# Four buffers for the last group's tiles and four sets for the combination, in a kernel of attention and routed experts

## The diff under test

The last group's second parts go to four places in `s_hl[0]`, and its turned tiles to four places in `s_hl[1]` and `xT_out`; the waits that guarded the single buffers are kept for the other group only. In the post slots, the splits of its tiles stand one slot apart, and the turns and projections three apart, so that a tile's projection stands behind the turn of the next tile. The combination gets four sets of `y_got` and `c_work`, in weight buffers that are no longer used. The combinations of the group before the last stand nine slots apart in place of twelve, and those of the last group four apart, from four slots ahead of the post slots on.

```diff
         if g in BY_PE:
-            at = experts_at + 4 * j if g == XG else place["post", 0, 0] + 1 + 6 * j
-            O_SPLIT.append(at + 1)
+            at = experts_at + 4 * j if g == XG else place["post", 0, 0] + 3 * j
+            O_SPLIT.append(at + 1 if g == XG else place["post", 0, 0] + 1 + j)
             O_TURN.append(at + 4)
-            O_PROJECT.append(at + 7)
+            O_PROJECT.append(at + (7 if g == XG else 8))
...
-    C_AT = [base[XG + 1] + 20 + 13 * t if t < EARLY else O_SPLIT[t] + 8 if t // GT in BY_PE else
-            base[t // GT + 1] + 34 + 12 * (t % GT) for t in range(NT)]
+    C_AT = [base[XG + 1] + 20 + 13 * t if t < EARLY else place["post", 0, 0] - 4 + 4 * (t % GT) if t // GT == NG - 1
+            else base[t // GT + 1] + 34 + (9 if t // GT == NG - 2 else 12) * (t % GT) for t in range(NT)]
...
-        c_work = [sb(f"c_work{i}", [P, 2 * D], F32) for i in range(2)]
...
-        o_rest, oT = o_hl[0][:, 1, :], cut(flat(o_hl[1], BF16), 0, [2 * IC, P])
+        def o_rest_of(t):
+            return cut(flat(s_hl[0], BF16), t % GT, [INNER]) if t // GT == NG - 1 else o_hl[0][:, 1, :]
+
+        def oT_of(t):
+            last = cut(flat((s_hl[1], xT_out)[t % GT // 2], BF16), t % 2, [2 * IC, P])
+            return last if t // GT == NG - 1 else cut(flat(o_hl[1], BF16), 0, [2 * IC, P])
...
-        y_got = [cut(flat(w1_lo[0], F32), i, [TOP_K, D]) for i in range(2)]
+        y_got = [cut(flat(buf, F32), i, [TOP_K, D]) for buf in (w1_lo[0], w1_hi[0]) for i in range(2)]
+        c_work = [cut(flat(buf, F32), i, [2 * D]) for buf in (w1_hi[1], w2_hl[0]) for i in range(2)]
...
                     act.wait_ge(o_turned, by_pe(t_id) + 1)
-                    act.wait_ge(o_projected, t_id)
-                    for i in range(2):
-                        act.wait_ge(o_stored[i], 16 * ((t_id - by_pe(t_id)) // 2))
+                    if g == XG:
+                        act.wait_ge(o_projected, t_id)
+                        for i in range(2):
+                            act.wait_ge(o_stored[i], 16 * ((t_id - by_pe(t_id)) // 2))
...
                 if g in BY_PE:
-                    dve.wait_ge(o_turned, by_pe(t_id))
-                    for i in range(2):
-                        dve.wait_ge(o_stored[i], 16 * (u // 2))
-                    rest = o_rest
+                    if g == XG:
+                        dve.wait_ge(o_turned, by_pe(t_id))
+                        for i in range(2):
+                            dve.wait_ge(o_stored[i], 16 * (u // 2))
+                    rest = o_rest_of(t_id)
...
             def combine(t_id):
                 i = C_SEQ[t_id]
-                f, w = c_work[i % 2][:, 0:D], c_work[i % 2][:, D:2 * D]
+                f, w = c_work[i % 4][:, 0:D], c_work[i % 4][:, D:2 * D]
                 yield from clock.at(C_AT[t_id] + 8)
-                act.wait_ge(y_gathered[i % 2], 16 * TOP_K * (i // 2 + 1))
+                act.wait_ge(y_gathered[i % 4], 16 * TOP_K * (i // 4 + 1))
                 act.wait_ge(routed, N_ROUTE["all"])
-                act.wait_ge(c_times, i - 1)
+                act.wait_ge(c_times, i - 3)
...
                 yield from clock.at(C_AT[t_id])
-                pool.wait_ge(f_both, i - 1)
+                pool.wait_ge(f_both, i - 3)
```

More of the change, by code:

```diff
@@ L396, in build_program @@
         c_loaded = [sem(f"c_loaded{i}") for i in range(2)]
-        y_gathered = [sem(f"y_gathered{i}") for i in range(2)]
+        y_gathered = [sem(f"y_gathered{i}") for i in range(4)]
         x_copied = sem("x_copied")
@@ L588, in project_out @@
                 if g in BY_PE:
-                    turned = oT
+                    turned = oT_of(t_id)
                     yield from clock.at(O_TURN[t_id])
@@ L600, in project_out @@
                             cols = slice(c * P, (c + 1) * P)
-                            part = o_rest[:, cols] if k else att_top[g % 2][:, j, cols, 1]
+                            part = o_rest_of(t_id)[:, cols] if k else att_top[g % 2][:, j, cols, 1]
                             t = nc.tensor.transpose(view[:, (k * IC + c) * P:(k * IC + c + 1) * P], part,
@@ L827, in project_out @@
                     act.wait_ge(o_turned, by_pe(t_id) + 1)
-                    act.wait_ge(o_projected, t_id)
-                    for i in range(2):
-                        act.wait_ge(o_stored[i], 16 * ((t_id - by_pe(t_id)) // 2))
-                    cast(oT, where["oT", t_id].bitcast(BF16).rearrange(
+                    if g == XG:
+                        act.wait_ge(o_projected, t_id)
+                        for i in range(2):
+                            act.wait_ge(o_stored[i], 16 * ((t_id - by_pe(t_id)) // 2))
+                    cast(oT_of(t_id), where["oT", t_id].bitcast(BF16).rearrange(
                         "p (k c) -> p k c", k=2 * IC)).then_inc(oT_copied, 1)
@@ L842, in combine @@
                 i = C_SEQ[t_id]
-                f, w = c_work[i % 2][:, 0:D], c_work[i % 2][:, D:2 * D]
+                f, w = c_work[i % 4][:, 0:D], c_work[i % 4][:, D:2 * D]
                 yield from clock.at(C_AT[t_id] + 8)
-                act.wait_ge(y_gathered[i % 2], 16 * TOP_K * (i // 2 + 1))
+                act.wait_ge(y_gathered[i % 4], 16 * TOP_K * (i // 4 + 1))
                 act.wait_ge(routed, N_ROUTE["all"])
-                act.wait_ge(c_times, i - 1)
-                nc.scalar.activation(f, y_got[i % 2][:, 0, :], ACT.Copy,
+                act.wait_ge(c_times, i - 3)
+                nc.scalar.activation(f, y_got[i % 4][:, 0, :], ACT.Copy,
                                      scale=gate[0][:, t_id:t_id + 1]).then_inc(f_first, 1)
@@ L1173, in combine @@
                 dve.wait_ge(f_first, i + 1)
-                nc.vector.scalar_tensor_tensor(out=f, in0=y_got[i % 2][:, 1, :], scalar=gate[1][:, t_id:t_id + 1],
+                nc.vector.scalar_tensor_tensor(out=f, in0=y_got[i % 4][:, 1, :], scalar=gate[1][:, t_id:t_id + 1],
                                                in1=f, op0=ALU.mult, op1=ALU.add).then_inc(f_both, 1)
@@ L1317, in combine @@
                     nc.gpsimd.indirect_dma_start(
-                        y_got[i % 2][:, k, :], None, expert_rows,
-                        bass.IndirectOffsetOnAxis(gather_from[k][:, t_id:t_id + 1], 0)).then_inc(y_gathered[i % 2], 16)
+                        y_got[i % 4][:, k, :], None, expert_rows,
+                        bass.IndirectOffsetOnAxis(gather_from[k][:, t_id:t_id + 1], 0)).then_inc(y_gathered[i % 4], 16)
                 yield from clock.at(C_AT[t_id] + 15)
```

## The program it belongs to

```python
xn = _layernorm(x)
# s: attention, 8 heads of 64, one key and value head for all
q = l2norm((layer_norm(xn, norm_g) @ Wq) per head) * 4     # k the same, from Wkv
attn = softmax(q @ k.T);  o = attn @ v
s = layer_norm(o.reshape(b, n, 512) @ Wout, out_norm_g)
# g: eight experts, each row goes to two of them, 2560 rows an expert
h = gelu(xg @ w1 + b1);  y = h @ w2 + b2                   # per expert
g = silu(gate0 * y[row0] + gate1 * y[row1])                # per row: the combination
out = x + s * g
```

## The kernel as it stood

| what | value |
|---|---|
| median of 3 runs | 2748.58 us (2746.44 to 2753.82) |
| profiled execution, its own time | 2748.97 us |
| profiled execution, span | 2747.2 us |
| TensorE busy | 2609.3 us (95%) |
| VectorE busy | 2010.7 us (73%) |
| ScalarE busy | 1713.5 us (62%) |
| GpSimd busy | 700.3 us (25%) |
| mean granted TensorE clock | 0.984 |
| granted clock in the last of 40 slices | 0.7 |
| gathers of expert rows by GpSimd | 128, mean 1648 ns of the engine each |

### Its profile

One profiled execution on the slowest core, in us unless ns is written; L12 is line 12 of the kernel. 1 busy time (PEld: TensorE's weight loads), 2 busy tenths in 40 slices (PEclk: granted clock), 3 DMA queues, 4 the chain that ended last, 5 costly groups with the idle time before them and its releaser, 6 DMA issues. The chain is left out here.

```text
span 2747.2 us, 86870 instructions
## 1 busy us (share of the span) xinstructions
PE 2609.3 (95%) x38404; PEld 1765.5 (64%) x38469; DVE 2010.7 (73%) x3013; ACT 1713.5 (62%) x2259; POOL 700.3 (25%) x492
## 2 busy tenths in 40 slices
PE   4999999998899999999999999999999999999995
PEld 3566666665566656666666666676666666666664
DVE  5899999999887963334434434339999999999995
ACT  6777767756665664445545545537767767777663
POOL 3111121112888400000000000002343445444313
PEclk8999999999999999999999999999999999999997
DMA  3366565323665322332323322111344434334312
GB/s 104 87 140 140 134 144 144 88 60 95 183 163 157 94 53 72 98 87 78 100 76 90 98 58 79 47 45 43 77 80 103 79 81 95 74 72 92 64 47 37
DMA packets 405417, 251.34 MB, mean 91 GB/s; under 512 B 291432, under 2 KB 369200, under 8 KB 404784
## 3 DMA queue, kind: packets, MB, share of 16 engines
q1 hardware_dynamic: 383536, 203.82, 29.4%
q0 software_dynamic: 21504, 41.96, 7.1%
HBM read 65.32 MB, written 121.63 MB: 68 GB/s over the span
## 5 line engine op out<-in xcount | busy, mean ns | idle before, releaser
L1212 DVE TENSOR_TENSOR arena<-arena 128x1024 bf16<-128x1024 f32 (+1 forms) x1032 | 1216.4, 1211 | 101.0 <-ACT arena L861 97.5
L861 ACT ACTIVATE arena<-pair 128x1024 f32<-128x1024 f32 (+1 forms) x1032 | 1011.5, 1017 | 396.6 <-PE pair L641 392.9
L641 PE MATMUL pair<-qT,kT 64*128 64x512 f16 x6144 | 773.1, 380 | 45.1 <-ACT arena L861 41.6
L660 PEld LDWEIGHTS bank<-vhl,arena 128*128 128x128 bf16 x8192 | 544.6, 99 | 184.1 <-issue 176.9
L660 PE MATMUL bank<-vhl,arena 128*128 128x65 bf16 x8192 | 649.7, 193 | 0.2 <-issue 0.2
L662 PE MATMUL bank<-vhl,arena 128*128 128x64 bf16 x8192 | 647.0, 195 | 0.0
L662 PEld LDWEIGHTS bank<-vhl,arena 128*128 128x128 bf16 x8192 | 548.1, 97 | 7.3
L641 PEld LDWEIGHTS pair<-qT,kT 64*128 64x128 f16 x6144 | 254.8, 94 | 341.9 <-ACT arena L861 81.2
L1261 POOL TENSOR_TENSOR q_small<-q_small,minus_half 128x8 f32<-128x8 f32 x64 | 142.3, 2224 | 1278.5 <-DVE q_small L1119 1278.0
L868 ACT ACTIVATE h_f<-pair,b1T 128x512 f32<-128x512 f32 x320 | 219.0, 684 | 377.2 <-PE pair L685 376.7
L699 PE MATMUL bank<-w_hl,arena 128*128 128x256 bf16 x3840 | 426.9, 273 | 0.4
(11 more groups left out here) (191 smaller groups left out, 1793.8 us busy)
## 6 DMA issues: line engine op xcount, KB each, us to landing
routed_rows<-h_f SPq DMA_DIRECT2D x80, 256.0 KB, 2.9
expert_rows<-att SPq DMA_DIRECT2D x40, 512.0 KB, 2.9
raw<-in_L_ffn_w SPq DMA_DIRECT2D x32, 512.0 KB, 4.1
q_rows<-qhl SPq DMA_DIRECT2D x60, 256.0 KB
o_rows<-o_hl SPq DMA_DIRECT2D x56, 256.0 KB, 2.5
xn_rows<-s_hl SPq DMA_DIRECT2D x16, 512.0 KB, 3.3
out<-in_L_attn_x SPq DMA_DIRECT2D x16, 512.0 KB, 4.2
out<-w_lo POOLq DMA_DIRECT2D x64, 128.0 KB, 3.3
```

Of the source, the lines that this page charges most:

```text
L641: t = nc.tensor.matmul(into, kT[g // BG % 2][rows, k_part, keys], qT[g % 2][rows, h // 2 * 2 + q_part, :], start=(k_part + q_part == 0), s ...
L660: nc.tensor.matmul(bank[:, at:at + DH + 1], p_top[:, s, cols, 1], V[:, kb, 0:DH + 1], start=(kb == 0 and qb == 0), stop=False, skip_group_ ...
L861: nc.scalar.activation(p_f32[:, n % NP, columns(n)], pairs[n % 2][:, columns(n)], ACT.Exp).then_inc(exped, 1)
L1212: nc.vector.tensor_tensor(p_lo[:, n % NP, c], p_f32[:, n % NP, c], p_top[:, n % NP, c, 1], ALU.subtract).then_inc(lowed, 1)
```

## Measured

Run time stayed within half a per cent, down by 0.49%.

| what | before | after |
|---|---|---|
| median of eight runs, us | 2754.11 | 2740.68 |
| range of the runs, us | 2746.44 to 2756.22 | 2734.09 to 2743.24 |
| ratio, 95% interval | | 0.9951 (0.9940 to 0.9962) |
| profiled execution, its own time, us | 2748.97 | 2734.09 |
| profiled execution, span, us | 2747.2 | 2732.3 |

The kernel became faster by 0.49%, 13.4 us by the medians (10.5 to 16.5 by the interval). The median of before was 2748.58 us in its first three runs and 2754.11 over all eight, so times are compared here by the ratio, and traces by the tail, the stretch from the last division to the end of the span. The tail lost 14.2 us.

A forecast was written before the change was run, and what follows sets the result against it. The prediction took TensorE to bound the tail at 3.81 us a tile; its steps ended at 2732.1 us, 15.1 less than 2747.2, and 2748.6 - 15 gave 2733 us, 0.57% less, with a range of 2726 to 2740 us.

The forecast's parts named there:

- the ring: Tail after the attention: split, turn, cast, projection, statistics, then next split, 6.82 us a tile; four buffers free the splits from waiting.
- The pace of the tail: Last group's four tiles: TensorE sets the pace, turn 1.05 plus projection 2.76, 3.81 us a tile.
- its way to no gain: Tail: VectorE waits on GpSimd's tight list 3 us more per tile, attention's last steps delayed 1 us; time 2746 us.
- the sum: Tail: from division done at 2704.9 us through the four tiles and the store to 2732.1, 15.1 us less than 2747.2.
- the last statistics: Tail: four projections and two more turns, 13.1 us, lead to 2721.1; the statistics then end at 2722.4 us.
- 2.8 us from there to the last product: End of tail, all gathers issued: third tile's product, fourth tile's addition, tanh and two products, some 2.8 us, to 2725.2.
- the store and its landing: End of the program, after the last product: adds 6.85 us, reaching 2732.1 us.
- a saving of 3 us more: Tail with fewer gaps: if TensorE keeps a higher clock, some 3 us more are saved, until GpSimd's gathers set the pace.
- The moved combination work: Some 2 us of VectorE and ScalarE work goes under the attention and may cost 0.5 us there.

## Review

### Why the prediction came near in size by luck, was wrong in its pace, and missed its range

**What the time came from.** The main cause of the gain is the interleaved order of the last group's four tiles. Before, each tile was one turn of a ring of 6.82 us: split, turn, cast, projection, statistics, and only then the next split. With the old order put back into the changed kernel, the four buffers and four sets kept and the last combinations six slots apart in place of four, the period was 6.82 us again and the tail after the last division 38.0 us, against 28.1 us in the changed kernel and 42.3 us before. So 9.9 us of the tail's 14.2 hang on the order, and 4.3 us on the rest of the change, which is the earlier place of the combinations and the sets that they use. The forecast said that the single buffers and the list order of VectorE held the ring and that the change would break it, and it broke. Of the two, the list order alone is enough to hold it: with four buffers in the old order the period didn't move. The interleaved order with the single buffers wasn't tried, so it isn't shown that the buffers are needed. Four sets for the combination aren't: with two, and the last tile's gathers and combination two slots further back, the tail was 27.2 us.

**The pace of the tail.** The forecast said that TensorE would set it, with 1.05 us for a turn and 2.76 us for a projection, 3.81 us a tile. That step failed in both halves. Those durations were taken from a stretch with a granted clock of 0.50; in the changed kernel, where TensorE's gaps were under 1.6 us up to the third projection, the clock stayed at 1.00 up to 2718 us, and the first three projections took 1.47 to 1.49 us. That wasn't assured: in the kernel with two sets, with gaps of the same size, the clock was at 0.50 for the first projection (2.77 us). The Trainium skill, "TensorE: Matmul & The Clock Gate", section "Wait — 56ns, not 53.3ns?", gives 107 ns from start to start for 128 columns at the lower clock and 56 ns at the higher. The traces are close to both: four turns of 128 columns took 0.40 us at 0.50 (2712.62 to 2713.02, before), 100 ns each, and 0.22 us at 1.00 (2705.07 to 2705.29, after), 55 ns each. And the pace was set by GpSimd: its gathers, each about 1 us of the engine and 0.3 us of issue, stood in its queue ahead of the first tile's reciprocal root, VectorE waited 4.60 us for it, ScalarE's fourth cast waited behind VectorE, and TensorE idled 4.88 us and ran its last projection in 2.64 us. With the last four tiles' gathers moved up in GpSimd's list, all but the last two ahead of the tail, and nothing else changed, the tail fell by 6.1 us to 22.0 and every projection took 1.47 us. The forecast had named this mechanism, a tight list on GpSimd on which VectorE waits, but only as its way to no gain, with 3 us for every tile; it came as one wait of 4.60 us for the first tile.

**Why the sum still fitted.** By luck: two errors cancelled. Four projections and four turns took about 9.5 us of TensorE where the forecast had 15.2, and the wait for the root, with TensorE's idling of 4.88 us that it caused, took about as much back. The forecast had the last statistics end at 2722.4; the last normalisation ended at 2722.17. It had 2.8 us from there to the last product and 6.85 us for the store and its landing; measured were 2.9 (to 2725.06) and 6.94 us (2725.36 to 2732.3). Between the two lie 0.30 us from the end of the product to the store's issue, before (2740.05 to 2740.35) as after, which the sum left out. It named the higher clock as a saving of 3 us more, until the gathers set the pace; the clock held for three projections of four, but the gathers were the limit from the start.

**The moved combination work.** It was said to cost 0.5 us under the attention. The attention ended at 2704.86 us before and at 2704.20 after, but over six traces of almost the same code ahead of the tail that moment lay between 2704.2 and 2710.4, so half a microsecond can't be read.

**The range.** Measured were 2740.68 us, 0.68 us over a range that ended at 2740. As a ratio the forecast was 2733 / 2748.58 = 0.9943, inside the measured 0.9940 to 0.9962. What failed is the base: 2748.58 us was the median of three runs, and the same kernel had 2754.11 over eight runs and 2756.88 beside the experiments. With 2754.11 in its place, the same 15 us less make 2739 us, inside the range. No term of the sum was for the spread of the kernel before. The tail of the profiled runs, -14.2 us, came within 1 us of the forecast 15.1, by the same luck.

**Left open.** How much of the gain is the higher clock alone wasn't tried; a kernel of the old order in which TensorE stays at 2.4 GHz would tell. Also not tried is what makes the stretch ahead of the tail up to 6 us longer from run to run.

### What to carry to other kernels

When a ring of dependent steps is interleaved, price each step at both clocks, since durations read from a stretch at 0.50 need not hold in the denser one (2.76 us became 1.47), and then walk the list of every engine in order, the idle-looking one above all: GpSimd was busy 25% of the span before, and 81% of the changed kernel's tail from 2705 to 2715 us. A short operation that others wait for belongs ahead of long issues that nobody needs yet, or those issues belong in an earlier stretch. More buffers help only where the instruction order lets the next use start early. A forecast of half a per cent is best made as a ratio, with the spread of the baseline's runs in its range.

### What the runs showed of the hardware

- An indirect gather of 128 rows of 1 KB held GpSimd for about 1.0 us in the tail, with 0.3 us of issue ahead of it. While the attention still ran on the other engines it held it for 0.95 to 2.0 us (1.60 and 2.00 us from 2691.43 and 2693.33 us of the changed kernel's trace; 0.98 and 0.95 from 2700.42 and 2701.70 with the gathers moved up). Why it often takes longer there wasn't tested.
- In the changed kernel's tail the granted clock was 1.00 over TensorE's gaps of 0.88 to 1.55 us and through its gap of 4.88 us. It fell within the first microsecond of the projection behind that gap (0.69 from 2718 to 2719 us, 0.50 from 2719). With two sets of buffers it fell after gaps of 1.55 and 0.93 us, so that the first projection took 2.77 us, and the next three took 1.47 us each, the last of them behind a gap of 2.06 us. Gaps of the same size went with either level.
- From the start of the last accumulating store's issue on GpSimd to the end of the span it was 6.85 to 7.11 us in the six traces.
